# A one-block language-model tower: own instruction order for the first blocks, with the next block's gathers and sums moved into the first up phase

### What is the reference?

```python
h = rms_norm(rms_norm(emb_table[ids], w) @ proj.T)          # 8192 tokens x 512, ids below 128
z = layernorm(h) @ w_in.T                                   # split in xi and gate, 1024 each
xc = causal_depthwise_conv4(xi) + conv_b                    # per channel, 4 taps
h = h + (silu(xc) * D * silu(gate)) @ w_out.T               # the mix, 1024 -> 512
a = gelu(clip(round(layernorm(h) @ W1.T / 0.1)) * 0.1)      # up, 512 -> 2048
return h + a @ W2.T                                         # down, 2048 -> 512
```

### What does the change do?

Only the order of instructions on four engines changes; no instruction is added or left out. GpSimd asks for block 2's third tile of taps after the second tile's scale of block 1 and no longer ahead of the loop. ScalarE rounds the high part of the last weight quarter (`part_hi(9)`) inside the first pair of up(0), and takes `looked_hi(1, 1)` and `tanh(2, 0)` earlier. VectorE evicts and normalises block 0's first mix tile ahead of other work, sums the taps of tiles 0 and 1 of block 2 inside up(0), and has an order of its own for block 1, which begins with the eviction of the mix's first tile. TensorE does the test on the weights' low bits ahead of a look-up and of the last transpose.

```diff
             # GpSimd
             gather_taps(2, 1)
-            gather_taps(2, 2)
 ...
+                if n == 1:
+                    layer_rstd(n, 0)
                     gather_gate(m, 1)
+                    layer_rstd(n, 1)
+                    gather_taps(m, 2)
                     gather_z(m, 2)
+                    layer_rstd(n, 2)
                     gather_gate(m, 2)
+                    layer_rstd(n, 3)
                     gather_z(m, 3)
                     gather_taps(m, 3)
             # ScalarE
             looked_hi(1, 0)
-            part_hi(9)
+            looked_hi(1, 1)
             for p in range(NP):
                 quantise(0, p)
                 gelu(0, p)
-                if p < 3:
+                if p == 0:
+                    part_hi(9)
+                elif p < 3:
                     looked_hi(1, p + 1)
-                elif p == 6:
+                elif p == 5:
                     tanh(2, 0)
+            def first_conv_and_norm():
+                h_hi(2, 0)
+                tanh(2, 1)
+                xn_hi(1, 0)
+                h_hi(2, 1)
+                xn_hi(1, 1)
+                xn_hi(1, 2)
+                tanh(2, 2)
+                h_hi(2, 2)
+                xn_hi(1, 3)
+                tanh(2, 3)
+                h_hi(2, 3)
             # VectorE
             part_lo(2)
+            layer_stats(0, 0, 0)
             looked_gate(1, 1)
-            layer_stats(0, 0, 0)
+            layer_norm(0, 0, 0)
             part_lo(3)
-            layer_norm(0, 0, 0)
 ...
             looked_silu(1, 3)
+            looked_gate(1, 3)
+            looked_lo(1, 0)
+            looked_lo(1, 1)
             part_lo(7)
-            looked_gate(1, 3)
             for p in range(NP):
                 act_lo(0, p)
-                if p == 0:
-                    part_lo(8)
-                    looked_lo(1, 0)
-                elif p == 1:
-                    part_lo(9)
+                if p < 2:
+                    part_lo(8 + p)
+                elif p == 2:
+                    add_taps(2, 0)
                 elif p < 5:
                     looked_lo(1, p - 1)
-                elif p == 5:
-                    add_taps(2, 0)
-
-            add_taps(2, 1)
+                elif p == 6:
+                    add_taps(2, 1)
+            def first_conv_and_norm():
+                layer_stats(1, TT, 0)
+                silu(2, 0)
+                gate(2, 0)
+                layer_stats(1, TT, 1)
+                h_lo(2, 0)
+                silu(2, 1)
+                layer_norm(1, TT, 0)
+                layer_stats(1, TT, 2)
+                gate(2, 1)
+                layer_norm(1, TT, 1)
+                xn_lo(1, 0)
+                layer_stats(1, TT, 3)
+                h_lo(2, 1)
+                layer_norm(1, TT, 2)
+                xn_lo(1, 1)
+                finish(0, 0, 0)
+                add_taps(2, 2)
+                layer_norm(1, TT, 3)
+                xn_lo(1, 2)
+                silu(2, 2)
+                gate(2, 2)
+                finish(0, 0, 1)
+                h_lo(2, 2)
+                xn_lo(1, 3)
+                add_taps(2, 3)
+                silu(2, 3)
+                gate(2, 3)
+                h_lo(2, 3)
+                finish(0, 0, 2)
+                add_taps(3, 0)
+                finish(0, 0, 3)
             # TensorE
             turn_xn(2)
-            look_up(1, 3)
             pe.wait_ge(low_squared, LOW_QUADS)
             pe.wait_ge(h1_done, TT - 1)
             nc.tensor.matmul(pm[0][0:1, 0:LOW_QUADS], ones[:, :], low_sq[:, :], ...)
-            turn_xn(3)
+            look_up(1, 3)
             pe.wait_ge(low_known, 1)
             no_low = pe.value_load(low_flag[0:1, 0:1], min_val=0, max_val=1)
+            turn_xn(3)
             look_up_gate(1, 3)
```

More of the change, by code:

```diff
@@ L470, in _ @@
                 more = m + 1 < NB
-                if conv:
+                if n == 1:
+                    layer_rstd(n, 0)
                     gather_gate(m, 1)
-                layer_rstd(n, 0)
-                if conv:
+                    layer_rstd(n, 1)
+                    gather_taps(m, 2)
                     gather_z(m, 2)
-                layer_rstd(n, 1)
-                if conv:
+                    layer_rstd(n, 2)
                     gather_gate(m, 2)
+                    layer_rstd(n, 3)
                     gather_z(m, 3)
-                layer_rstd(n, 2)
-                if conv:
                     gather_taps(m, 3)
-                layer_rstd(n, 3)
+                else:
+                    if conv:
+                        gather_gate(m, 1)
+                    layer_rstd(n, 0)
+                    if conv:
+                        gather_z(m, 2)
+                    layer_rstd(n, 1)
+                    if conv:
+                        gather_gate(m, 2)
+                        gather_z(m, 3)
+                    layer_rstd(n, 2)
+                    if conv:
+                        gather_taps(m, 3)
+                    layer_rstd(n, 3)
                 if conv:
@@ L688, in activate @@
                     gelu(n, p)
-            conv_and_norm(1, True, True)
+                    if isinstance(n, int) and n == 1 and p == 3:
+                        tanh(n + 2, 0)
+            first_conv_and_norm()
             activate(1)
@@ L961, in activations @@
                         add_taps(n + 2, 1)
[L963 to L967, removed]
+            first_conv_and_norm()
+            activations(1, True)
+            with dve.Fori(0, NB - 4) as b:
+                slot_b = dve.snap(((b + 1) % 2) * TT)
+                slot_n = dve.snap((b % 2) * TT)
+                conv_and_norm(b + 2, slot_b, slot_n, True, True)
+                activations(b + 2, True)
             for n in (NB - 2, NB - 1):
```

### What does the profiler show before the change?

The page is one execution under the profiler, slowest core; times in us unless marked ns, Lnnn a source line. Parts: engine busy times, 40 slices in busy tenths (PEclk is TensorE's granted clock), DMA queues, the critical chain, the costliest instruction groups (busy, mean ns, idle before and its releaser), DMA issues.

```text
span 1295.8 us, 15928 instructions
## 1 busy us (share of the span) xinstructions
PE 1280.8 (99%) x5879; PEld 578.8 (45%) x5879; DVE 830.3 (64%) x920; ACT 603.4 (47%) x622; POOL 493.9 (38%) x500
## 2 busy tenths in 40 slices
PE   8999899999999999999999999999999999999998
PEld 3444344444444444444444444444444444444444
DVE  4887957667585666758666675866657586663321
ACT  3878254362725427272543727345272634527061
POOL 1132653435455244544524353452525444240100
PEclk9999999999999999999999999999999999999999
DMA  9733994949779495977949597694949869580200
GB/s 375 304 114 128 256 265 114 274 149 244 206 195 269 112 236 188 241 216 180 283 106 254 172 235 227 170 284 110 268 154 243 228 166 247 146 219 0 49 16 34
DMA packets 242414, 248.75 MB, mean 192 GB/s; under 512 B 190675, under 2 KB 190803, under 8 KB 240342
## 3 DMA queue, kind: packets, MB, share of 16 engines
q0 software_dynamic: 45440, 163.60, 41.1%
q1 hardware_dynamic: 196950, 84.85, 29.3%
HBM read 183.63 MB, written 19.67 MB: 157 GB/s over the span
## 4 chain that ended last, share of the span: by engine, by line
PE 89%; DMA 3%; DVE 3%; ACT 2%; issue 1%; POOL 1%; SPq 1%; DVEq 0%; ACTq 0%
PE py L1069 32%; PE pf L1051 32%; PE pm L1027 24%; DMA w1t<-in_L_attn_w_in_dram 1%; DMA h_t<-th 1%; PE pf L1087 1%; ACT a_t L603 1%; ACT act L612 1%; ACT a_t L608 0%; DVE zbuf L789 0%; DVE zbuf L764 0%; ACT h_t L568 0%; SPq L330 0%; DVE zbuf L769 0%; PE pm L989 0%
## 5 line engine op out<-in xcount | busy, mean ns | idle before, releaser
L1051 PE MATMUL pf<-xn_t,w1t 128*128 128x512 f16 x2048 | 444.8, 379 | 0.1
L1069 PE MATMUL py<-w2t,a_t 128*128 128x512 f16 x2048 | 444.6, 379 | 0.0
L1027 PE MATMUL pm<-wot,h_t 128*128 128x512 f16 x1536 | 336.5, 380 | 3.4 <-DVE h L810 3.4
L834 DVE TENSOR_TENSOR a_t<-act,a_t 128x1024 f16<-128x1024 f32 x128 | 156.3, 1224 | 238.2 <-ACT act L612 238.1
L1051 PEld LDWEIGHTS pf<-xn_t,w1t 128*128 128x128 f16 x2048 | 200.3, 98 | 242.0 <-ACT a_t L603 0.8
L1069 PEld LDWEIGHTS py<-w2t,a_t 128*128 128x128 f16 x2048 | 200.4, 98 | 241.6
L789 DVE TENSOR_TENSOR zbuf<-zbuf,tapbuf 128x1024 f32<-128x1024 f32 x168 | 205.5, 1223 | 70.6 <-DMA tapbuf<-tap_rows,ids 66.2
L400 POOL DMA_INDIRECT tapbuf<-tap_rows,ids x168 | 201.8, 1201 | 93.5 <-DVE zbuf L789 51.0
L1027 PEld LDWEIGHTS pm<-wot,h_t 128*128 128x128 f16 x1536 | 150.6, 98 | 185.9 <-DVE h L810 3.9
L586 ACT ACTIVATE th<-zbuf 128x1024 f32<-128x1024 f32 x56 | 59.0, 1053 | 247.8 <-DVE zbuf L789 138.3
L603 ACT ACTIVATE a_t<-pf 128x1024 int16<-128x1024 f32 x128 | 130.6, 1020 | 87.5 <-PE pf L1051 87.4
(11 more groups left out here) (123 smaller groups left out, 513.1 us busy)
## 6 DMA issues: line engine op xcount, KB each, us to landing
out_dram<-out_sb SPq DMA_DIRECT2D x64, 256.0 KB, 5.6
a_t<-in_L_ffn_W_dram SPq DMA_DIRECT2D x6, 1024.0 KB, 7.1
w1t<-in_L_attn_w_in_dram SPq DMA_DIRECT2D x4, 1024.0 KB, 16.4
tapbuf<-tap_rows,ids POOLq DMA_INDIRECT x168, 6.1
h<-in_L_attn_conv_w_dram SPq DMA_DIRECT2D x1, 2048.0 KB, 12.9
a_t<-in_L_attn_w_out_dram SPq DMA_DIRECT2D x2, 1024.0 KB, 24.4
tap_rows<-w2t SPq DMA_DIRECT2D x4, 512.0 KB, 12.1
xn_t<-act SPq DMA_TRANSPOSE x120, 4.2
```

The source lines that it names most:

```text
L834: nc.vector.tensor_tensor(a_t[:, 1, 2 * p:2 * p + 2, :], act32[:, p % 2, :, :], a_t[:, 0, 2 * p:2 * p + 2, :], ALU.subtract).then_inc(a_lo ...
L1027: mm = nc.tensor.matmul(pm[t % 2][:, :], h_t[:, s, k, t * P:(t + 1) * P], wot[:, w, k, :], start=(k == 0 and s == w), stop=(k == KI - 1 an ...
L1051: mm = nc.tensor.matmul(pf[p % 2][:, j, :], w1t[:, w, k, cols], xn_t[:, s, k, :], start=(k == 0 and w == s), stop=(k == KD - 1 and (w, s) ...
L1069: mm = nc.tensor.matmul(py[t % 2][:, :], a_t[:, s, k, tile], w2t[:, w, k, :], start=(k == 0 and s == w), stop=(k == KF - 1 and (s, w) == p ...
```

### What were the times without the change?

| | us |
|---|---|
| median of 3 runs (lowest to highest) | 1300.16 (1297.6 to 1305.49) |
| profiled execution, its own time | 1297.6 |
| profiled execution, span | 1295.8 |
| TensorE busy in the span | 1280.8 (99%) |
| VectorE, ScalarE, GpSimd busy | 830.3 (64%), 603.4 (47%), 493.9 (38%) |

### Did it help?

Change in run time: +1.4%.

The changed kernel took 1319.36 us (median of 5 executions, 1311.96 to 1324.12) against 1300.16 us before. The ratio is 1.0138, with a 95% interval of 1.0094 to 1.0183: slower by about 19 us, outside the forecast range. The profiled execution took 1318.55 us.

What follows compares the result with a forecast made beforehand. The prediction took TensorE to set the end, busy for 1280.8 of 1295.8 us. Gains of 3.4 + 1.5 + 1.1 + 0.4 = 6.4 us off 1300.2 gave 1294 us, range 1289 to 1300.

Steps and rivals of the forecast that it cites:

- The gain in block 1's mix: Mix of block 1, third tile: its 3.38 us wait for the first tile's eviction goes, plus 1.5 us of lower clock.
- The gain in the start: Block 0's start: first transpose about 1.1 us forward, and the 0.90 us around the low-bits test shrinks by about 0.4.
- ScalarE's tighter list in up(0): In up(0): ScalarE's later rounding uses up about 0.9 us of slack without stopping TensorE.
- a new order on the other engines can only give back idle times of TensorE: Whole kernel: TensorE, busy 1280.8 of 1295.8 us, can regain only its idle times and the clock lost behind them.
- The sum of the forecast: Whole kernel: 3.4 + 1.5 + 1.1 + 0.4 = 6.4 us gained of 1300.2, or 0.5%.
- the strongest way to a slower kernel: Blocks 1 and 2: later taps or ScalarE's tighter list cause some 10 us waits and a clock drop, 1304 us.

### Why was the prediction wrong?

The main cause of the measured outcome is the place of three gathers on GpSimd. The change asks for the convolution taps of block 2's third tile after the second scale of block 1 (133.66 us) and no longer as soon as their buffers are free. There they meet four other gathers and six transposes within 12.6 us; the transposes then take about three times as long to land (a median of 14.2 us for 5.1), and up(1) waits for its transposed input. With this one line put back in its early place and the rest of the change kept, the kernel took 1295.76 us, 0.9956 of the kernel before (0.9927 to 0.9985), where the whole change had given 1.0138 (1.0094 to 1.0183). With GpSimd's part of the change alone, in the kernel before, it took 1319.28 us (1.0153).

- **The gain in block 1's mix was right.** The forecast was that the third tile's wait of 3.38 us goes, with 1.5 us of lower clock behind it. The mix ran from 117.46 to 138.18 without a stop, where it had run from 119.67 to 145.63, so it is 5.2 us shorter for 4.9 forecast. VectorE evicted the first tile at 124.95, and 128 had been expected.
- **The gain in the start was right in kind and small in size.** Forecast were 1.1 us at the first transpose and 0.4 us around the test on the low bits. Up(0) started at 89.82 and not at 92.04, so 2.2 us earlier; counted from the start of the same mix tile (62.82 and 62.53) it is 2.5 us, since executions already differ by that point (61.23 to 62.82 us in four of the kernels). The mis-sized term is the first: the wait at the first transpose, 2.00 us, went entirely. In place of the 0.90 us around the test stands a wait of 0.55 ahead of up(0), about the 0.4 us less that was forecast.
- **ScalarE's tighter list in up(0) cost nothing**, as forecast: up(0) took 27.80 us with no wait in it.
- **The step that failed is the claim that a new order on the other engines can only give back idle times of TensorE.** It also sets when transfers start. The sum of the forecast (3.4 + 1.5 + 1.1 + 0.4 us) counted VectorE's and ScalarE's work alone; the later taps stand in it at nothing, without a reason. Asking for taps later was named only as the strongest way to a slower kernel, with waits of some 10 us and 1304 us in all; it had no chance of its own, and all outcomes slower by over 1% together had 0.03. It came about at more than twice that size: 10.81 us ahead of up(1), 4.71 and 6.48 us inside it, and some 6.5 us of matmuls at the lower clock behind them.
- **What the forecast should have read** was GpSimd's list beside the DMA share. In the kernel before the DMA share, in steps of 8 us, was already 1.01 to 1.12 from 136 to 168 us, and that is where the change puts the three gathers. Left in their old place in the list they go out from 121.51 us on, once the sum of the second tile has been moved forward. In the changed kernel the DMA share is 0.00 from 120 to 128 us and 1.05 to 1.37 from 136 to 168 us. The change left the engines idle and then filled them.
- **With that line put back the number comes near the forecast, in part by luck.** The gain was then 5.6 us (1295.76 against 1301.33 for the kernel before, measured with it), for 6.4 forecast. In the profile 7.45 us were won by the start of down(0) and 3.7 were left at block 2's mix, since waits of 3.1 us ahead of and in up(1) had come in, which the forecast did not have.
- **It was traffic, not the wait for these taps.** With the taps asked for early, and three equal gathers that nobody waits for in the crowded place, the kernel took 1316.40 us (1.0101), and up(1) waited 13.62 us at its start. With the same three gathers ahead of the early taps it took 1297.73 us (0.9972), and up(1) started without a wait. Traffic also makes gathers late that someone does wait for: the stops inside up(1) of the changed kernel go back to VectorE, which waited 9.28 us for block 3's taps ahead of work that up(1) needs.
- **VectorE's own order is a lesser part.** With the normalisation of block 1's last tile put ahead of the sum, the kernel took 1312.02 us (1.0066, 1.0025 to 1.0108), and up(1) still waited 12.73 us at its start.

On the traffic, the Trainium skill, page "DMA: Bandwidth & Descriptors", section "Issuing engines are not separate DMA queues", says that transfers started by ScalarE, SyncE or GpSimd all end up on the same 16 DMA engines and interleave. The runs agree with it: three more gathers on GpSimd's queue, which nobody waits for, took the transposes on SyncE's queue from a median of 5.0 us to land, and 8.9 at most, to a median of 8.4 us and 19.8 at most.

On the clock, the granted clock was 0.50 from 172 to 180 us, after TensorE had stood idle from about 166 us; that is the lower of its two levels, 1.2 GHz of 2.4. The Trainium skill, page "TensorE: Matmul & The Clock Gate", section "What's actually happening", calls the throttled state the default, released by activity. The trace agrees in kind, since the clock was back at 0.97 from 180 to 184 us, once TensorE had been at work again.

### What carries over to other kernels?

When a change moves the issue of a transfer, look up the DMA share at the old place and at the new one, and which small transfers are in flight at the new one: a bulk prefetch belongs where the engines are idle, even if its consumer is far away. A small transfer that feeds the bottleneck engine (here the transposes ahead of up) can pay for bulk traffic that is put beside it, though not all of it counts: four gathers beside these transposes cost nothing that was seen (a median of 5.0 us to land), seven did (14.2). To tell traffic from waiting, add transfers of the same size that nobody waits for, once at each place.

### What did the runs show of the hardware?

Under the pile of transfers the DMA engines' throughput fell while their busy share rose. DMA queues from 145 to 175 us (queue, kind: packets, MB, share of 16 engines), of the kernel before:

```profile
q0 software_dynamic: 1346, 4.91, 59.1%
q1 hardware_dynamic: 8675, 2.58, 51.4%
```

and of the changed kernel:

```profile
q1 hardware_dynamic: 4023, 0.99, 61.8%
q0 software_dynamic: 1008, 3.67, 57.0%
```

A packet of SyncE's queue took 0.514 x 16 x 30 us / 8675 = 28 ns before and 0.618 x 16 x 30 us / 4023 = 74 ns after; one of GpSimd's queue took 211 and 271 ns. The packets had not grown (some 300 and 250 bytes in SyncE's queue, 3.6 KB in GpSimd's both times), so each took longer for the same bytes or fewer. The slow stretch goes on for some time: behind the seven gathers (129.76 to 142.37 us) five more go out from 150.06 to 158.76, and from 160 to 164 us the engines still moved only 54 GB/s at a share of 1.45.

The number of gathers alone does not decide it. With four in the 12.6 us from 129.75 on (the one line put back) the transposes of block 1's normalised tiles landed in 5.0 us (median). With six within 11.3 us (GpSimd's part alone in the kernel before) it was 12.5 us, with seven within 12.6 us 14.2. But the kernel before had six within 13.1 us too (128.06 to 141.19), four of them ahead of the first transpose at 134.08, and there the transposes landed in 5.1 us. Whether it is the overlap with transposes in flight that counts was not tried by itself, and what inside the DMA engines makes the packets slow stays open.
